# Quantizing the input of the gate and up products on GpSimd instead of ScalarE and VectorE, and a maximum over partitions by a TensorE transpose

## The chip, the cores and the metric

The kernel runs on one core of a Trainium2 chip. Its metric is the device time of one execution in microseconds (us). The core has a matrix engine (TensorE, PE in the rows, PEld for its weight loads), three engines for elementwise work (VectorE or DVE, ScalarE or ACT, GpSimd or POOL) and SyncE (SP), which starts transfers. The engines have a queue each and wait for one another on semaphores. SBUF is the working memory of 128 partitions, PSUM the memory of eight banks that TensorE writes.

## The reference, cut to what matters

A token mixer and an attention layer with an MLP give `h` for 16 batches of 333 tokens and 256 features. The change lies in the last layer:

```
def _act_fake_quant(x, clip_factor):
    scale = sigmoid(clip_factor) * max(abs(x)) / 127
    return clip(round(x / scale), -128, 127) * scale

xq   = _act_fake_quant(layernorm(h), clip_x)             # one scale for all 16 batches
gate = einsum('bsh,ih->bsi', xq, quantized(w_gate))      # 256 -> 704
up   = einsum('bsh,ih->bsi', xq, quantized(w_up))
hid  = _act_fake_quant(silu(gate) * up, clip_down)       # again one scale for all
out  = h + einsum('bsi,hi->bsh', hid, quantized(w_down))
```

Both scales need the largest absolute value of the whole tensor, so each is a barrier: nothing behind it starts before the last batch in front of it is done.

## The kernel before, in words

Tokens of a batch lie on partitions in three tiles (128, 128, 77). A planned pipeline (`layers`, with an order written out for each engine) handles mixer, attention and MLP of all 16 batches, two in flight. It ends with every batch's `h2` in SBUF, the mean `mv2` and the reciprocal deviation `r2` of each token, and `zmax`, a largest absolute normalized value for each partition and batch. Everything named below comes after it.

**First barrier.** VectorE reduces `zmax` to one column `sc[:, 0:1]` (L1277). GpSimd's `across()` (L1417) makes the largest over partitions, `sc[:, 1:2]`, with `partition_all_reduce`. VectorE goes on at L1279: scales, `za` and `zb` (factor and offset of each token, one column for each batch and tile).

**Gate and up stage.** Batches go in pairs, 0 to 7. For a batch, `over_step` on ScalarE computes `zy = za * h2 + zb` in three instructions of 256 columns (L965); `round_z` on VectorE rounds by adding and subtracting 1.5 * 2^23 (L1294, f32 to bf16) and clips to 127 and -128 (L1296, bf16); `turn_zi` on TensorE transposes `zi` in six pieces into a PSUM bank (L765); `copy_xq` on ScalarE copies them to `xq` (L972). `zy`, `zi` have a buffer for each of the two batches of a pair.
The pair's products are 11 units (`NU`), `gated` on each engine: TensorE makes four products for gate and up into two of six banks (L782), ScalarE the silu (L984), VectorE the product of both (L1309). Unit u uses bank pair u % 3, so TensorE waits until VectorE has finished the unit three before. VectorE also takes largest absolute values (`largest`, L1300) after unit 5 and after unit 10. Work for the next pair is put between the units: `over_step` at units 0 and 3, `round_z` at 2 and 5, `turn_zi` at 5 and 8, `copy_xq` at 6 and 9:

```
OVER_AT, ROUND_AT, TURN_AT, COPY_AT = (0, 3), (2, 5), (5, 8), (6, 9)
```

For pair 0 it all runs before the first unit. Each engine works its queue in order: a `turn_zi` that waits for `zi` holds every unit behind it.

**Second barrier.** The same again for the hidden values: VectorE reduces `hmax` (L1321), GpSimd's second `across()`, VectorE's L1323 and after.

**Down stage.** ScalarE scales and rounds the hidden values (L995, L996, L1000), VectorE clips (L1330, L1334), TensorE multiplies (L798, L800), VectorE scales the result to `otmp` (L1342, L1344), GpSimd adds `h2` into `outbuf` (L1428, L1429), and SyncE stores it (L485, L487). `otmp` and `outbuf` have two buffers each, for even and odd batches: VectorE's `rescale` waits for GpSimd's addition of two batches before, GpSimd's addition for the transfer of two batches before.

Of the kernel before, what the change touches and what calls it, by code (L numbers as in the profile page):

```python
# [7 lines left out]
ALU = mybir.AluOpType  # L8
ACT = mybir.ActivationFunctionType
AX = mybir.AxisListType  # L10

P = 128
B = 16
# [8 lines left out]
TILES = 3  # L22
# [9 lines left out]
QMAX = 127.0  # L32
MAGIC = 1.5 * 2.0 ** 23
# [5 lines left out]
OVER_AT, ROUND_AT, TURN_AT, COPY_AT = (0, 3), (2, 5), (5, 8), (6, 9)  # L39
# [26 lines left out]
def fusion_layer(nc, A, out):  # L66
    ctx = ExitStack()
    with ctx:
# [3 lines left out]
        def sem(name):  # L72
            return ctx.enter_context(nc.semaphore(name))


        ident = sb("ident", [P, P])
# [261 lines left out]
        zy_ready = sem("zy_ready")  # L338
        zr_ready = sem("zr_ready")
# [16 lines left out]
        amax_ready = sem("amax_ready")  # L356
        x_ready = [sem(f"x_ready{s}") for s in SLOTS]
# [135 lines left out]
        def _(pe):  # L493
# [291 lines left out]

            for b in SLOTS:
                turn_zi(0, 0, b)
            pair_loop(pe, gated)

# [17 lines left out]
        def _(act):  # L807
# [166 lines left out]
            def gated(i, par, more):  # L974
                for u in range(NU):
                    if more and u in OVER_AT:
                        over_step(i + 1, OVER_AT.index(u))
                    if more and u in COPY_AT:
                        copy_xq(i + 1, 1 - par, COPY_AT.index(u))
                    n = i * NU + u  # L980
                    act.wait_ge(gu_done, n + 1)
                    act.wait_ge(hidn_ready, n + (u < 2))
                    a = FC if u == NU - 1 else u % FC
                    a_(sg[u % 3], PS[2 * (u % 3)][:, 0:T], ACT.Silu, scale=c12[:, 0, a:a + 1]).then_inc(silu_ready, 1)  # L984
# [21 lines left out]
        def _(dve):  # L1006
# [271 lines left out]
            dve.wait_ge(amax_ready, 1)  # L1278
            tt(sc[:, 2:3], sc[:, 1:2], sigc[:, 0:1], ALU.mult).then_inc(zscale_ready, 1)  # L1279
# [23 lines left out]
            def gated(i, par, more):  # L1303
                for u in range(NU):
                    if more and u in ROUND_AT:
                        round_z(i + 1, ROUND_AT.index(u))
# [15 lines left out]
            dve.wait_ge(amax_ready, 2)  # L1322
            tt(sc[:, 4:5], sc[:, 1:2], sigc[:, 1:2], ALU.mult).then_inc(zscale_ready, 1)  # L1323
# [34 lines left out]
        def _(pool):  # L1358
# [57 lines left out]
            def across():  # L1416
                g.partition_all_reduce(sc[:, 1:2], sc[:, 0:1], P, bass.bass_isa.ReduceOp.max).then_inc(amax_ready, 1)  # L1417

            pool.wait_ge(zmax_ready, 1)
            across()  # L1420
            pool.wait_ge(zmax_ready, 2)
            across()
# [59 lines left out]
```

## Time and profile before

| | |
|---|---|
| median of 3 runs | 1028.84 us (1028.31 to 1029.17) |
| the profiled execution | 1028.28 us |
| its span | 1025.4 us |
| busy: TensorE, VectorE, ScalarE, GpSimd | 895.3, 693.2, 472.0, 215.5 us |
| mean granted TensorE clock | 0.951 of full |
| planned pipeline ends, about | 845 us |
| gate and up stage | 856 to 954.5 us |
| down stage | 955 to 1025 us |

The span is that of the profiled execution, from its first to its last instruction; the execution's own time is 2.88 us longer. Times in the rows count from the span's start. A line number is that of the kernel's source before the change.

### The profile page before, as it was taken

The page shows a single profiled execution, that of the slowest core. Times are in us where ns is not written, and L with a number is a line of the kernel's source. Part 1 is how long each engine was busy: PE and PEld are TensorE (multiplying, and loading weights), DVE is VectorE, ACT ScalarE, POOL GpSimd, SP SyncE. Part 2 cuts the span into 40 slices and gives each one's busy share as a digit, 9 for nine tenths or more (in the row PEclk, how much of TensorE's full clock was granted, in tenths as well). Part 3 has the DMA queues.
Part 4 walks back from the last instruction along what each step waited for, and adds up shares of the span by engine and source line. Part 5 has one row for each costly group of instructions (what it writes and reads, how often), then busy time and mean ns, then how long its engine had stood idle before and what let it go on. Part 6 is the DMA issues. An engine that isn't in the chain of part 4 may idle for free.

```text
span 1025.4 us, 14668 instructions
## 1 busy us (share of the span) xinstructions
PE 895.3 (87%) x4844; PEld 632.9 (62%) x4844; DVE 693.2 (68%) x1700; ACT 472.0 (46%) x880; POOL 215.5 (21%) x213
## 2 busy tenths in 40 slices
PE   3789999999999999999999999999988565676585
PEld 3566767677777767676767777776656342333253
DVE  3777677766767676767776676767746335999575
ACT  1234353545444444445353544444433126877681
POOL 2212222213131312222221213131311000000077
PEclk9799999999999999999999999999979587999698
DMA  6500000000000000000000000000000000000023
GB/s 174 150 1 22 3 24 1 25 2 24 0 24 0 24 0 24 5 19 24 0 24 0 24 0 24 0 24 0 4 0 1 1 0 1 0 0 1 1 93 120
DMA packets 18138, 22.01 MB, mean 21 GB/s; under 512 B 2765, under 2 KB 14526, under 8 KB 18110
## 3 DMA queue, kind: packets, MB, share of 16 engines
q1 hardware_dynamic: 18110, 21.66, 7.3%
q8 instruction: 15, 0.25, 0.1%
q14 instruction: 13, 0.11, 0.0%
HBM read 16.20 MB, written 5.46 MB: 21 GB/s over the span
## 4 chain that ended last, share of the span: by engine, by line
issue 40%; PE 36%; DVE 11%; POOL 6%; SPq 2%; ACT 2%; DMA 2%; POOLq 0%; DVEq 0%; ACTq 0%
PE bank L731 12%; PE bank L720 11%; PE bank L615 5%; PE bank L556 2%; POOL arena L1395 2%; DVE arena L1080 2%; POOL arena L1383 2%; DVE arena L1255 1%; PE bank L601 1%; DVE arena L1228 1%; ACT arena L932 1%; DMA out<-wts 1%; POOL wts L1429 1%; PE bank L660 1%; DVE arena L1177 1%
## 5 line engine op out<-in xcount | busy, mean ns | idle before, releaser
L1383 POOL TENSOR_TENSOR arena<-arena,poolc 128x3 f32<-128x3 f32 (+1 forms) x48 | 38.7, 807 | 494.8 <-DVE arena L1092 494.8
L731 PE MATMUL bank<-wts,arena 128*128 128x256 f32 (+1 forms) x576 | 129.5, 379 | 0.7 <-ACT arena L939 0.7
L615 PE MATMUL bank<-arena,wts 128*128 128x333 f32 x384 | 119.3, 446 | 1.5 <-DVE arena L1158 0.8
L720 PE MATMUL bank<-arena,wts 128*128 128x333 f32 x384 | 113.3, 451 | 2.4 <-ACT arena L932 1.2
L731 PEld LDWEIGHTS bank<-wts,arena 128*128 128x128 f32 (+1 forms) x576 | 100.0, 176 | 24.0 <-issue 1.2
L642 PE MATMUL bank<-wts,arena 128*128 128x256 f32 x384 | 96.7, 396 | 8.8 <-DVE arena L1211 8.8
L720 PEld LDWEIGHTS bank<-arena,wts 128*128 128x128 f32 x384 | 72.2, 191 | 43.3 <-ACT arena L932 10.7
L642 PEld LDWEIGHTS bank<-wts,arena 128*128 128x128 f32 x384 | 72.0, 194 | 34.1 <-DVE arena L1211 15.8
L615 PEld LDWEIGHTS bank<-arena,wts 128*128 128x128 f32 x384 | 71.3, 190 | 30.6 <-DVE arena L1158 1.3
L1243 DVE TENSOR_TENSOR h<-bank,arena 128x256 f32 (+3 forms) x48 | 17.3, 416 | 94.7 <-PE bank L731 94.7
L939 ACT ACTIVATE arena<-bank,b1c 128x333 f32<-128x333 f32 x96 | 51.2, 534 | 39.0 <-PE bank L720 39.0
L570 PE MATMUL bank<-wts,arena 128*128 128x256 f32 x256 | 63.9, 395 | 3.0 <-ACT arena L837 3.0
L782 PE MATMUL bank<-wts,wgT 128*128 128x333 bf16 (+1 forms) x192 | 40.9, 315 | 29.3 <-DVE arena L1309 28.3
L857 ACT ACTIVATE arena<-bank,cols 128x333 f32<-128x333 f32 x32 | 18.4, 626 | 99.3 <-PE bank L601 99.3
L1236 DVE SCALAR_TENSOR_TENSOR arena<-arena 128x666 f32<-128x666 f32 x48 | 40.6, 846 | 24.5 <-ACT arena L939 24.5
L570 PEld LDWEIGHTS bank<-wts,arena 128*128 128x128 f32 x256 | 49.2, 197 | 11.7 <-ACT arena L837 3.4
L984 ACT ACTIVATE wts<-bank,c 128x333 f32<-128x333 f32 x88 | 45.1, 537 | 22.3 <-PE bank L782 21.8
L798 PE MATMUL bank<-wdT,wts 128*128 128x256 bf16 (+1 forms) x240 | 39.5, 302 | 16.8 <-DVE wts L1334 16.8
L1217 DVE SCALAR_TENSOR_TENSOR arena<-arena,bank 128x256 f32<-128x256 f32 x48 | 20.2, 476 | 49.9 <-PE bank L642 49.9
L1309 DVE SCALAR_TENSOR_TENSOR arena<-bank,c,wts 128x333 f32 (+1 forms) x88 | 46.0, 557 | 11.2 <-ACT wts L984 10.1
L1110 DVE RECIPROCAL arena<-arena 128x512 f32<-128x512 f32 x16 | 53.4, 3340 | 0.0
L946 ACT ACTIVATE arena<-arena 128x666 f32<-128x666 f32 x48 | 36.2, 753 | 35.9 <-DVE arena L1236 35.9
(177 smaller groups left out, 1745.1 us busy)
## 6 DMA issues: line engine op xcount, KB each, us to landing
arena<-in_x SPq DMA_DIRECT2D x32, 256.0 KB, 3.5
out<-wts SPq DMA_DIRECT2D x16, 256.0 KB
wts<-in_W SPq DMA_DIRECT2D x2, 768.0 KB, 9.6
arena<-in_txt SPq DMA_DIRECT2D x16, 77.0 KB
out<-wts SPq DMA_DIRECT2D x16, 77.0 KB
arena<-in_w_down SPq DMA_DIRECT2D x1, 704.0 KB, 8.0
arena<-in_w_gate SPq DMA_DIRECT2D x1, 640.0 KB, 7.5
arena<-in_w_up SPq DMA_DIRECT2D x1, 640.0 KB, 6.8
```

Of the source, the lines that this page charges most:

```text
L570: last = mm(bank[:, c * L:(c + 1) * L], src[:, st, c * P:(c + 1) * P], ew[:, st, :], start=(st == 0), stop=(st == 1))
L615: last = mm(bk[b][:, 0:T], W[:, k, m * P:(m + 1) * P], w.xn[:, k, 0:T], start=(k == 0), stop=(k == KC - 1))
L642: last = mm(bk[b][:, (t % 2) * D:(t % 2 + 1) * D], a[:, k, t * P:(t + 1) * P], W[:, k, :], start=(k == 0), stop=(k == KC - 1))
L720: last = mm(bk[(m + 2) % 3][:, 0:T], W1[:, k, m * P:(m + 1) * P], w.xn2[:, k, 0:T], start=(k == 0), stop=(k == KC - 1))
L731: last = mm(bk[2 - t][0:n, 0:D], w.hid[:, k, t0:t0 + n], W2[:, k, :], start=(k == 0), stop=(k == MC - 1), skip_group_check=True)
L782: last = mm(bank[rows, 0:T], w_[:, k, a * P:min(FF, (a + 1) * P)], xq[par][b][:, k, 0:T], start=(k == 0), stop=(k == KC - 1))
L939: a_(w.hid[:, m, :], bk[(m + 2) % 3][:, 0:T], ACT.Identity, bias=b1c[:, m:m + 1]).then_inc(hl_ready, 1)
L984: a_(sg[u % 3], PS[2 * (u % 3)][:, 0:T], ACT.Silu, scale=c12[:, 0, a:a + 1]).then_inc(silu_ready, 1)
L1110: v.reciprocal(tq, tq).then_inc(tqr_ready, 1)
L1236: stt(hh, hh, 0.01, hh, ALU.mult, ALU.max).then_inc(lk_ready, 1)
L1309: stt(hidden[:, i, u, :], PS[2 * (u % 3) + 1][:, 0:T], c12[:, 1, a:a + 1], sg[u % 3], ALU.mult, ALU.mult).then_inc(hidn_ready, 1)
L1383: g.tensor_tensor(w.rs[:, 0, 0:n], w.pw[:, 0, 0:n], poolc[:, 0:n], ALU.pow).then_inc(sem_r, 1)
```

## The change

On GpSimd, `across()` is gone. Instead, once VectorE has rounded the two batches of pair 0, GpSimd does scaling, rounding and clipping for batches 2 to 15 in a loop, in the same buffers `zy` and `zi`. It waits only for its own earlier steps and for the transposes of the batch two before. ScalarE's `over_step` and VectorE's `round_z` stay for pair 0 alone. The largest value over partitions is now made by TensorE, which transposes the column `sc[:, 0:1]`, spread over 128 columns, into PSUM bank 6 in float32, and VectorE, which reduces the 128 columns of each partition.

```diff
+            def across(n):
+                pe.wait_ge(zmax_ready, n)
+                nc.tensor.transpose(PS[6][:, 0:P], sc[:, 0:1].to_broadcast([P, P]), ident[:]).then_inc(amax_ready, 1)
+
+            across(1)
             for b in SLOTS:
                 turn_zi(0, 0, b)
             pair_loop(pe, gated)
+            across(2)
...
             def gated(i, par, more):
                 for u in range(NU):
-                    if more and u in OVER_AT:
-                        over_step(i + 1, OVER_AT.index(u))
                     if more and u in COPY_AT:
                         copy_xq(i + 1, 1 - par, COPY_AT.index(u))
...
             dve.wait_ge(amax_ready, 1)
+            v.tensor_reduce(sc[:, 1:2], PS[6][:, 0:P], AX.X, ALU.max).then_inc(across_ready, 1)
+            dve.wait_ge(across_ready, 1)
             tt(sc[:, 2:3], sc[:, 1:2], sigc[:, 0:1], ALU.mult).then_inc(zscale_ready, 1)
...
             def gated(i, par, more):
                 for u in range(NU):
-                    if more and u in ROUND_AT:
-                        round_z(i + 1, ROUND_AT.index(u))
                     a = FC if u == NU - 1 else u % FC
...
             dve.wait_ge(amax_ready, 2)
+            v.tensor_reduce(sc[:, 1:2], PS[6][:, 0:P], AX.X, ALU.max).then_inc(across_ready, 1)
+            dve.wait_ge(across_ready, 2)
             tt(sc[:, 4:5], sc[:, 1:2], sigc[:, 1:2], ALU.mult).then_inc(zscale_ready, 1)
...
-            def across():
-                g.partition_all_reduce(sc[:, 1:2], sc[:, 0:1], P, bass.bass_isa.ReduceOp.max).then_inc(amax_ready, 1)
-
-            pool.wait_ge(zmax_ready, 1)
-            across()
-            pool.wait_ge(zmax_ready, 2)
-            across()
+            pool.wait_ge(zi_ready, 2)
+            for j in range(2, B):
+                b = j % 2
+                pool.wait_ge(zr_ready, j + 1)
+                for t in range(TILES):
+                    n = j * TILES + t
+                    last = g.tensor_scalar(zy[b][:, t, :], h2[:, j, t, :], za[:, n:n + 1], zb[:, n:n + 1], ALU.mult, ALU.add)
+                last.then_inc(zyp_ready, 1)
+                pool.wait_ge(zyp_ready, j - 1)
+                pool.wait_ge(zt_done, j + 1)
+                g.tensor_scalar(zi[b], zy[b], MAGIC, MAGIC, ALU.add, ALU.subtract).then_inc(zr_ready, 1)
+                pool.wait_ge(zr_ready, j + 3)
+                g.tensor_scalar(zi[b], zi[b], QMAX, -QMAX - 1.0, ALU.min, ALU.max).then_inc(zi_ready, 1)
```

## Rows read from the trace of the kernel before

**Rows 1.** The page's first line and its busy times by engine.

```profile
span 1025.4 us, 14668 instructions
...
PE 895.3 (87%) x4844; PEld 632.9 (62%) x4844; DVE 693.2 (68%) x1700; ACT 472.0 (46%) x880; POOL 215.5 (21%) x213
```

**Rows 2.** Windows, one pair: stretch, its length, busy us of each engine, granted clock, DMA.

```profile
869.00:881.00 12.00, 8.24 (x60) 4.47 (x60) 11.07 (x17) 9.48 (x19) 0.00 (x0) 1.00 0.00 0
```

**Rows 3.** Timeline, VectorE, pair 1: start, us, engine, line, operation, count [idle before].

```profile
869.80 2.23 DVE L1300 TENSOR_REDUCE hmax<-arena  x1
...
872.89 0.56 DVE L1294 TENSOR_SCALAR wts<-wts 128x768 bf16<-128x768 f32 x1
...
880.38 1.26 DVE L1309 SCALAR_TENSOR_TENSOR arena<-bank,c,wts 128x333 f32 x2 [0.58 <-ACT wts L984]
881.78 2.23 DVE L1300 TENSOR_REDUCE hmax<-arena  x1
```

**Rows 4.** Timeline, VectorE, the last pair.

```profile
941.47 2.23 DVE L1300 TENSOR_REDUCE hmax<-arena 128x1 f32<-128x1998 f32 x1
...
945.59 1.70 DVE L1309 SCALAR_TENSOR_TENSOR arena<-bank,c,wts 128x333 f32<-128x333 f32 x3 [0.47 <-ACT wts L984]
...
950.96 1.26 DVE L1309 SCALAR_TENSOR_TENSOR arena<-bank,c,wts 128x333 f32<-128x333 f32 x2 [0.47 <-ACT wts L984]
952.26 2.23 DVE L1300 TENSOR_REDUCE hmax<-arena 128x1 f32<-128x1998 f32 x1
```

**Rows 5.** Timeline around the first barrier, to the end of batch 1's clipping.

```profile
845.50 0.17 DVE L1277 TENSOR_REDUCE sc<-zmax 128x1 f32<-128x16 f32 x1
848.85 0.38 POOL L1417 PARTITION_ALL_REDUCE sc<-sc  x1 [5.61 <-issue]
849.26 0.16 DVE L1279 TENSOR_TENSOR sc<-sc,sigc 128x1 f32<-128x1 f32 x1 [3.58 <-POOL sc L1417]
...
854.12 0.36 DVE L1296 TENSOR_SCALAR wts<-wts 128x768 bf16<-128x768 bf16 x1
```

**Rows 6.** Timeline around the second barrier.

```profile
954.53 0.17 DVE L1321 TENSOR_REDUCE sc<-hmax 128x1 f32<-128x16 f32 x1
...
955.18 0.16 DVE L1323 TENSOR_TENSOR sc<-sc,sigc 128x1 f32<-128x1 f32 x1 [0.48 <-POOL sc L1417]
```

**Rows 7.** GpSimd's sequencer, two lines: count, ns min/median/max, first and last start.

```profile
L1417 POOLq MODIFY_POOL_CONFIG  x2: 11/11/11, 843.2 to 843.2; - x2
...
L1428 POOLq MODIFY_POOL_CONFIG  x16: 11/11/11, 968.6 to 1018.4; - x16
```

**Rows 8.** Timeline, TensorE: transposes, and a unit of the last pair.

```profile
819.79 1.37 PE L601 MATMUL bank<-ident,arena 128*128 128x128 f32 x6 [5.05 <-DVE arena L1228]
...
876.18 0.51 PE L765 MATMUL bank<-identb,wts 128*128 128x128 bf16 x6
876.65 0.46 PE L782 MATMUL bank<-wts,wgT 128*128 128x333 bf16 x2
...
949.61 0.46 PE L782 MATMUL bank<-wts,wgT 128*128 128x333 bf16 x2 [1.53 <-DVE arena L1309]
```

**Rows 9.** Timeline, GpSimd, additions of the down stage.

```profile
975.35 1.26 POOL L1428 TENSOR_TENSOR wts<-wts,h 128x512 f32<-128x512 f32 x1 [20.20 <-issue]
...
993.52 2.45 POOL L1428 TENSOR_TENSOR wts<-wts,h 128x512 f32<-128x512 f32 x1 [0.90 <-DMA out<-wts]
...
1000.27 2.38 POOL L1428 TENSOR_TENSOR wts<-wts,h 128x512 f32<-128x512 f32 x1 [0.91 <-DMA out<-wts]
```

**Rows 10.** GpSimd's instructions by line: count, ns min/median/max, first and last start, shape.

```profile
L1373 POOL MEMSET arena<- x1: 742/742/742, 1.8 to 1.8; 128x768 f32 x1
...
L1404 POOL TENSOR_TENSOR arena<-arena x16: 1545/2089/2092, 45.1 to 770.6; 128x768 f32<-128x768 f32 x16
...
L1400 POOL TENSOR_TENSOR arena<-arena x16: 192/194/327, 43.0 to 746.9; 128x3 f32<-128x3 f32 x16
...
L1395 POOL TENSOR_TENSOR arena<-arena,poolc x16: 1320/1320/1341, 41.4 to 745.2; 128x6 f32<-128x6 f32 x16
```

More of the change, by code:

```diff
@@ L338, in fusion_layer @@
         zy_ready = sem("zy_ready")
+        zyp_ready = sem("zyp_ready")
         zr_ready = sem("zr_ready")
@@ L356, in fusion_layer @@
         amax_ready = sem("amax_ready")
+        across_ready = sem("across_ready")
         x_ready = [sem(f"x_ready{s}") for s in SLOTS]
```

## Prediction

> **What bounds the kernel now.** I read the page's head first [rows 1], then the windows by stage, VectorE's (DVE's) own timeline through the gate and up products, the handovers around them, and last GpSimd's timeline and the chain of waits in the down product. TensorE is busy 87% of the 1025.4 us [rows 1], but that is mostly the first 840, which the change doesn't touch.
>
> In the gate and up stage VectorE is the bound: busy 11.07 of 12.00 us for one pair of batches, TensorE 8.24 at full clock [rows 2]. Pairs follow each other at 11.98 us (reduce of 869.80 to that of 881.78). Within one the DVE does eleven gated products, two large reductions and twice a rounding and a clipping (0.56 us and, from the end of the prologue, 0.36) [rows 3, 5]. It sits idle little: 0.58 us at unit 9, where three PSUM bank pairs are not enough to hide the path product, silu, gated product [rows 3]. The last pair has no next batch to prepare and shows the stage without this work: 10.79 us from reduce to reduce (941.47 to 952.26), with a new hole of 0.47 us at unit 3, which the rounding had filled before [rows 4]. So the removed 2 x (0.56 + 0.36) = 1.84 us of DVE work is worth 11.98 - 10.79 = 1.2 at the most.
>
> In the down stage the chain that ended last runs from 975.35 us through GpSimd's additions and the output transfers without a break: even additions start 6.75 us apart (993.52, 1000.27), each at once behind an output DMA, and the DVE's rescale waits for GpSimd [rows 9]. GpSimd is the bound there, and it starts late: its sequencer switches the pool configuration at 968.6, right after the first batch is ready, and the first addition starts at 975.35, 6.75 us later [rows 7, 9].
>
> **The change, part by part.**
>
> *First maximum over partitions.* Before: the DVE's reduction ends at 845.67, the all-reduce starts only at 848.85, 5.65 us after the configuration switch of 843.2, and the DVE goes on at 849.26: 3.59 us [rows 5, 7]. After: one f32 transpose, a reduction over 128 columns of PSUM, two handovers. Six f32 transposes took 1.37 us at the low clock, a lone one with its weight load at most 0.55; the reduction 0.3 (between 0.17 for 16 columns and the products on PSUM), handovers 0.05 each: about 1.0 [rows 5, 8]. **Gain 2.55**, bounds 2.2 to 2.8.
>
> *Second maximum.* Before: 954.70 to 955.18, 0.48 us, since the library was already there [rows 6]. After: the same 1.0. **Loss 0.5**, nothing hides it: ScalarE's scaling of the hidden values waits behind it.
>
> *The two transposes on TensorE's queue* delay nothing else: behind the first stand pair 0's transposes, behind the second the down product, and both wait for results of the same maximum.
>
> *Work taken from ACT and DVE in pairs 0 to 6.* A looped pair becomes the last pair's 10.79, plus 0.47 for the six transposes that TensorE still does before unit 5 (876.18 to the next product), plus about 0.25 of register work that looped pairs show and the last doesn't: 11.5 against 11.98 [rows 3, 4, 8]. Six pairs give 3.0. Pair 0 gives 1.6: there ScalarE's scaling stood in front of the first silu and of the fourth, at the low clock. **Gain 4.6 if GpSimd keeps up**, bounds 3.0 (nothing in pair 0) and 8.4 (1.2 in each of seven).
>
> *What GpSimd now has to do for a batch.* Three scalings of 256 columns with two column operands, one rounding of 768 (add, subtract, f32 to bf16), one clipping of 768 (min, max, bf16 to bf16), with two waits on its own semaphores. It does this for 14 batches in a row, and the pair's budget is 11.5 us, so 5.7 for a batch. Before shows no such instruction on GpSimd. Floor: its memset, a plain write of 768 columns, 0.74 us [rows 10]; all work at that rate is 2.4 us a batch. The nearest computing row is the addition of 768 columns, 1.545 us at best; with 0.20 us fixed (a 3-column product) that is 1.76 ns a column [rows 10]. One such pass for each instruction: 3 x 0.65 + 2 x 1.55 + 0.2 = 5.2 us a batch, just hidden. But these instructions apply two operators each, and GpSimd's time depends on the operator: pow takes 1.32 us for 6 columns, a product 0.19 for 3 [rows 10], so a software loop is doing the arithmetic. I price an operator as a pass. A product with a sum can be one step, so the scalings stay at one pass, 0.65. Add then subtract cannot be fused, since the rounding between them is the point, and min then max neither; both also convert bf16, of which no row exists: two passes, 0.20 + 768 x 3.51 ns = 2.90 each. **P = 3 x 0.65 + 2 x 2.90 + 0.2 = 8.0 us a batch.** With two passes everywhere it is 9.3; with a third for the conversion in the rounding, 10.6.
>
> At 8.0 GpSimd sets the stage, 16 us for a pair. The sum along its chain: it may start when the DVE has finished batch 1 (854.12 + 0.36, less the 2.55 gained: 851.9) [rows 5]. Fourteen batches end at 851.9 + 14 P. Behind the last stand TensorE's queue and so the whole of units 8 to 10 of pair 6: transposes 0.47, product to gated product 1.35 (949.61 to 950.96), three gated products at about 0.58, a reduction 2.23, together 5.8, and then pair 7, 10.8 [rows 4, 8]. So the stage ends at 868.5 + 14 P = **980.5**, against 954.5 [rows 6]: **+26.0**. The DVE's removed work then buys nothing. TensorE's transposes for batch 2i + 2 stand before unit 5 of the running pair and those for 2i + 3 before unit 8, so it is TensorE that waits, and everything queued behind it.
>
> *What goes with the all-reduce.* With no other library in the program, the switch before the first output addition should have no loading behind it: 6.75 us earlier on the chain that ended last [rows 7, 9]. The Trainium skill says so too (GPSIMD Engine Reference, Instruction dispatch): the first call into a freshly loaded kernel library costs about 6 us that no row shows as busy; the trace agrees, with 5.65 and 6.75. **Gain 6.75**, bounds 0 (the scalings or the additions bring a switch of their own) and 9.5: an addition takes 2.45 us beside the DVE's clipping against 1.26 alone [rows 9], and an earlier GpSimd could have its additions fall elsewhere in some of the six later pairs; the 2.75 beyond 6.75 is an estimate, a bit over two of those 1.2 us stretches.
>
> *Sum.* +26.0 + 0.5 - 6.75 = +19.75 on the profiled execution's 1028.28, since the first maximum is already in the 851.9; that is 1048.0. The median of the runs lies 0.56 above: **1048.6, say 1049 us**. The break-even is P = (954.5 + 6.75 - 0.5 - 868.5) / 14 = 6.6; each microsecond of P beyond is worth 14.
>
> **The rivals.**
>
> *A: GpSimd keeps up (P under 5.7).* Speaks for it: one pass an instruction gives 5.2, and one input tensor is read instead of two. Against: two operators each, margin 0.5 us. Then 2.55 + 4.6 - 0.5 + 6.75 = 13.4 us faster: **1015.4**, and 1012.7 with the full 9.5. The Trainium skill takes this side (GPSIMD Engine Reference, Engine selection): one-input elementwise work runs at roughly one element a cycle there; by it a batch would be an estimated 3 us (one column at 1.2 GHz is 0.83 ns). It also warns that GpSimd is the wrong engine for ordinary elementwise work. No row here shows a one-input computing instruction on GpSimd.
>
> *B: the operators are dearer than a pass (P over 9.3).* For: pow, at (1.32 - 0.20) / 6 = 0.19 us a column [rows 10]. Against: add, subtract, min and max are as simple as the addition, whose whole pass with two inputs costs 1.76 ns a column. From **1067** at 9.3 to 1085 at 10.6; the two-slot buffer would have TensorE waiting with a falling clock as well.
>
> *C: as forecast, but a configuration switch still loads before the additions.* The switch is in the program at each addition, sixteen times, also where nothing is loaded [rows 7], so its presence tells nothing. **1055.4**.
>
> *D: between (P 5.7 to 6.8)*: 1016 to 1031.
>
> **How the numbers follow.** Forecast (P 6.8 to 9.3, no reload) 0.44; C 0.13; B 0.16; A 0.20; D 0.07, of which 0.03 lies within the 0.2% (2.1 us) that a measurement can tell. So faster 0.24, same 0.03, slower 0.73. The likeliest case's own range is 1032 to 1067. The cases have both signs, and to leave out no more than 2 in 10 the range must take in A: 1013 to 1072.
>
> **What the profile after would show.** GpSimd's five instructions a batch: their mean durations are the test, and their sum against 5.7 and 8.0; if they run back to back from about 852 us for 112 us, with TensorE idle before the transposes and the DVE at (11.07 - 1.84) / 16 = 58%, the forecast holds. If GpSimd shows waits on the transposes, A holds, and reductions stand 11.5 us apart. The first maximum: 1.0 us from reduction to product. The first output addition within 0.3 us of the first rescale shows the loading gone. Wrong would make it: a rounding at 1.5 us or less, a DVE slowed by GpSimd's reads, or a TensorE whose clock falls in the longer waits, which would lengthen pair 7 and the start of the down stage.

## The result: faster, where slower was forecast

The changed kernel takes 1022.21 us (median of four runs, 1021.39 to 1023.48) against 1028.69 for the kernel before on the same chip (1028.31 to 1029.17). The ratio is 0.993, with a 95% interval of 0.9915 to 0.9945. The forecast was 1049 us and slower. The time lies in the range (1013 to 1072), but the sign was wrong. The rival that happened is A: GpSimd keeps up.

The profiled execution took 1023.03 us, its span 1021.2. The head of its page, beside [rows 1], shows GpSimd 75.6 us busier and ScalarE 18.6 us less.

```profile
span 1021.2 us, 14544 instructions
...
PE 899.6 (88%) x4846; PEld 637.2 (62%) x4846; DVE 686.1 (67%) x1674; ACT 453.4 (44%) x838; POOL 291.1 (29%) x281
```

GpSimd's instructions from 853 to 932 us of the changed kernel, grouped by line and shape (count, then busy us and mean ns, then idle time before them):

```profile
L1434 POOL TENSOR_SCALAR wts<-wts 128x768 bf16<-128x768 f32 x14 | 38.9, 2780 | 1.2
L1430 POOL TENSOR_SCALAR wts<-h,za,zb 128x256 f32<-128x256 f32 x42 | 23.0, 560 | 10.0 <-DVE wts L1304 8.7
L1436 POOL TENSOR_SCALAR wts<-wts 128x768 bf16<-128x768 bf16 x14 | 11.6, 828 | 1.2
```

This is the disputed price. The rounding (L1434) takes 2.78 us, where 2.90 had been put down for it. The clipping (L1436) takes 0.83 where 2.90 had been put down too. The timeline gives the period of a batch:

```profile
859.29 1.64 POOL L1430 TENSOR_SCALAR wts<-h,za,zb 128x256 f32<-128x256 f32 x3
861.02 2.78 POOL L1434 TENSOR_SCALAR wts<-wts 128x768 bf16<-128x768 f32 x1
863.89 0.83 POOL L1436 TENSOR_SCALAR wts<-wts 128x768 bf16<-128x768 bf16 x1
864.82 1.64 POOL L1430 TENSOR_SCALAR wts<-h,za,zb 128x256 f32<-128x256 f32 x3
```

From 859.29 to 864.82 is P = 5.53 us. Half a pair of the other engines is 5.72, as VectorE's timeline shows (beside [rows 3]). One sign of rival A did not appear: GpSimd doesn't wait for the transposes. It runs back to back from 853.74 to 931.03 us, because it starts late and is only 0.19 us a batch quicker than its budget; and TensorE waits for it only once, 2.6 us in pair 0. VectorE's timeline:

```profile
869.72 2.23 DVE L1308 TENSOR_REDUCE hmax<-arena  x1
...
879.76 1.26 DVE L1315 SCALAR_TENSOR_TENSOR arena<-bank,c,wts 128x333 f32 x2 [0.57 <-ACT wts L990]
881.16 2.23 DVE L1308 TENSOR_REDUCE hmax<-arena  x1
```

881.16 less 869.72 is 11.44, against 11.98 in [rows 3]. The largest value over partitions, beside [rows 5], takes 0.89 us from the end of the reduction (847.34 + 0.17) to the product at 848.40, instead of 3.59:

```profile
847.34 0.17 DVE L1283 TENSOR_REDUCE sc<-zmax 128x1 f32<-128x16 f32 x1
...
847.56 0.47 PE L790 MATMUL bank<-ident,sc 128*128 128x128 f32 x1 [6.22 <-DVE sc L1283]
848.07 0.29 DVE L1285 TENSOR_REDUCE sc<-bank 128x1 f32<-128x128 f32 x1 [0.57 <-PE bank L790]
848.40 0.16 DVE L1287 TENSOR_TENSOR sc<-sc,sigc 128x1 f32<-128x1 f32 x1
```

Stage by stage, for the two profiled executions, from the starts of the rows named (us):

| stretch | before | after | difference |
|---|---|---|---|
| span's start to the reduction of `zmax` | 845.50 | 847.34 | +1.84 |
| first maximum, end of reduction to product | 3.59 | 0.89 | -2.70 |
| product to second large reduction of pair 0 | 20.54 | 21.32 | +0.78 |
| six pairs behind it | 71.67 | 68.33 | -3.34 |
| last pair, reduction to reduction | 10.79 | 10.98 | +0.19 |
| second maximum | 0.48 | 0.90 | +0.42 |
| product to the span's end | 70.22 | 68.83 | -1.39 |

The first row is taken as no effect: no instruction in it is changed, and it ended anywhere between 845.50 and 849.96 in the fourteen profiled executions of this study. Without it the sum is -6.0 us, as the medians say (-6.5).

So three questions were left. Is P really the term on which the sign hung? Why did pair 0 lose 0.8 us where a gain of 1.6 stood? And why was the loading of the library, 6.75 us on the chain that ended last, worth only 1.4?

### The profile page after: what moved, and what is told of

Read it like the earlier page. It is cut to its first block and busy times, and to the rows that moved or that the text cites. A ratio compares the mean times of both kernels' runs of the same rounds, so it can differ in the third digit from the quotient of the medians.

```text
span 1021.2 us, 14544 instructions
## 1 busy us (share of the span) xinstructions
PE 899.6 (88%) x4846; PEld 637.2 (62%) x4846; DVE 686.1 (67%) x1674; ACT 453.4 (44%) x838; POOL 291.1 (29%) x281
## 5 line engine op out<-in xcount | busy, mean ns | idle before, releaser
L617 PE MATMUL bank<-arena,wts 128*128 128x333 f32 x384 | 120.0, 448 | 1.5 <-DVE arena L1164 0.8
L722 PE MATMUL bank<-arena,wts 128*128 128x333 f32 x384 | 115.4, 457 | 2.3 <-ACT arena L940 1.2
L784 PE MATMUL bank<-wts,wgT 128*128 128x333 bf16 (+1 forms) x192 | 43.6, 333 | 23.4 <-DVE arena L1315 22.4
L1223 DVE SCALAR_TENSOR_TENSOR arena<-arena,bank 128x256 f32<-128x256 f32 x48 | 20.2, 476 | 49.3 <-PE bank L644 49.3
L1403 POOL TENSOR_TENSOR arena<-arena,poolc 128x6 f32<-128x6 f32 x16 | 21.2, 1325 | 109.5 <-DVE arena L1096 109.5
```

The lines of the kernel that those rows point to most:

```text
L617: last = mm(bk[b][:, 0:T], W[:, k, m * P:(m + 1) * P], w.xn[:, k, 0:T], start=(k == 0), stop=(k == KC - 1))
L722: last = mm(bk[(m + 2) % 3][:, 0:T], W1[:, k, m * P:(m + 1) * P], w.xn2[:, k, 0:T], start=(k == 0), stop=(k == KC - 1))
L784: last = mm(bank[rows, 0:T], w_[:, k, a * P:min(FF, (a + 1) * P)], xq[par][b][:, k, 0:T], start=(k == 0), stop=(k == KC - 1))
```

## The experiments

Twelve kernels ran. A table at the end of this section lists them all; its stages are read in the same way as above, each from one profiled execution. Each ratio is to runs of the kernel before on the same chip.

**One half of the change at a time.** First the kernel before with TensorE's maximum alone; ScalarE and VectorE still quantize.

```diff
-            def across():
-                g.partition_all_reduce(sc[:, 1:2], sc[:, 0:1], P, bass.bass_isa.ReduceOp.max).then_inc(amax_ready, 1)
...
+            def across(n):
+                pe.wait_ge(zmax_ready, n)
+                nc.tensor.transpose(PS[6][:, 0:P], sc[:, 0:1].to_broadcast([P, P]), ident[:]).then_inc(amax_ready, 1)
```

> The kernel before with only the two maxima over partitions moved to TensorE; ScalarE and VectorE keep the scaling, rounding and clipping. Both theories: first barrier 0.89 us instead of 3.59, second 0.90 instead of 0.48, pairs 11.98 us apart as before. Theory (the loading in front of the first output addition was mostly absorbed, because the down stage soon returns to a rhythm of 6.7 us a pair that GpSimd, VectorE's clipping and the output transfer make among them): the first addition starts 6.7 us earlier against the start of the stage, the stage ends only 1 to 2 us earlier, in all 3 to 4.5 us faster than before, about 1025. Rival (the prediction's own step: the loading counts in full): 9 us faster, about 1019.7.

1024.34 us, ratio 0.9943 (0.9926 to 0.9961): as expected. By the ratios about four fifths of what the whole change gains comes from this half, though the intervals are wide beside it. Of its stages, the first maximum is again 0.89 us, and the down stage (66.52 us) 3.7 shorter than before; why not all of that need be the loading, see batch 2 below. One of its pairs (pair 1) took 12.87 us, with a granted clock of 0.60 from 870 to 874 us; the others 11.98.

Then the kernel after with its two maxima put back to `partition_all_reduce`, GpSimd quantizing:

```diff
-            def across(n):
-                pe.wait_ge(zmax_ready, n)
-                nc.tensor.transpose(PS[6][:, 0:P], sc[:, 0:1].to_broadcast([P, P]), ident[:]).then_inc(amax_ready, 1)
...
+            def across():
+                g.partition_all_reduce(sc[:, 1:2], sc[:, 0:1], P, bass.bass_isa.ReduceOp.max).then_inc(amax_ready, 1)
```

> The changed kernel with the all-reduce kept on GpSimd for both maxima. Theory: the pairs are 11.44 us apart as in the changed kernel (3.3 us gained over six pairs); the first barrier costs 3.6 us again; and GpSimd, which has loaded the all-reduce's library, has to load once more before its first scaling, which then starts about 6.5 us later than in the changed kernel, so TensorE's hold in pair 0 grows from 3.0 to 7 us or more. In all 1026 to 1030 us, no gain to speak of. Rival (the scaling needs no library, so only the additions load again): first scaling right behind batch 1's clipping, about 1025.

1029.57 us, ratio 1.0003 (0.9992 to 1.0014). GpSimd's quantizing alone gains nothing, although its pairs are 11.44 apart too. What it wins in the pairs (3.3 us), pair 0 loses (3.13). The timeline of GpSimd at the start of this kernel shows a part of why:

```profile
849.33 0.38 POOL L1415 PARTITION_ALL_REDUCE sc<-sc  x1 [5.60 <-issue]
...
856.63 1.64 POOL L1425 TENSOR_SCALAR wts<-h,za,zb 128x256 f32<-128x256 f32 x3 [6.91 <-PE bank L767]
```

Between the all-reduce and the first scaling lies a second loading of 6.9 us, this time back to the ordinary instructions: GpSimd's configuration switch stands at 849.7. The row puts the idle time down to TensorE, but the first scaling waits by program only for VectorE's last clipping of pair 0, which ended at 854.98, and GpSimd starts 1.65 us after that, in the kernel after 0.12. Most of the loading is thus hidden behind the quantizing of pair 0: counted from the product, GpSimd starts 1.5 us later than in the kernel after, not 6.5 as expected. TensorE waits 4.2 us for it, in two holds of which the longer is 3.3, not 7 or more, against 2.6; and the granted clock is 0.58 from 16 to 22 us behind the product, against 0.72. The expected time came true, the size of its cause did not. By the ratios the halves alone give -5.9 and +0.3 us and together -7.2; the 1.6 us by which they would help each other are within the intervals. What the profiles show is pair 0: +3.13 in this kernel, +0.78 in the kernel after.

**The price that decides.** The rounding done twice for each batch, the first time in place.

```diff
+                g.tensor_scalar(zy[b], zy[b], MAGIC, MAGIC, ALU.add, ALU.subtract).then_inc(zm_ready, 1)
+                pool.wait_ge(zm_ready, j - 1)
                 g.tensor_scalar(zi[b], zy[b], MAGIC, MAGIC, ALU.add, ALU.subtract).then_inc(zr_ready, 1)
```

> The changed kernel with GpSimd's rounding done twice for each batch (the result is the same, since a rounded value stays as it is), so a batch takes 5.53 + 2.8 + 0.1 = 8.4 us instead of 5.53. If the prediction's chain for a GpSimd that sets the stage holds (start of GpSimd + 14 batches + 16.6 to 16.8 us behind the last), the gate and up stage ends at 853.7 + 14 x 8.4 + 16.7 = 988 us against 951.3, and the execution takes 1058 to 1060 us. Rival (the double buffers hide part of it): under 1050.

1057.73 us, of a single execution. Its timeline of VectorE, at the end of the gate and up stage, then that of TensorE in the middle of it:

```profile
985.60 2.23 DVE L1309 TENSOR_REDUCE hmax<-arena 128x1 f32<-128x1998 f32 x1
987.87 0.17 DVE L1328 TENSOR_REDUCE sc<-hmax 128x1 f32<-128x16 f32 x1
```

```profile
902.80 0.82 PE L768 MATMUL bank<-identb,wts 128*128 128x128 bf16 x6 [4.87 <-POOL wts L1439]
```

P is 8.38 us here. The forecast's chain puts the end of the stage at 868.5 + 14 P = 985.8; this kernel reaches the reduction of `hmax` at 987.9; of the 2.1 us between them 0.6 is its later start (846.11 us for the reduction of `zmax`, against 845.50), and the rest lies behind GpSimd's last batch: 18.0 us, where the forecast had 16.6, with TensorE's first products at 0.76 instead of 0.46. Pairs are 16.77 apart, twice 8.38. So the chain was right, and a P of 8 would have given the forecast's time within a few microseconds: for 8.38 the forecast's own sum gives about 1054, and 1057.7 was measured. For the sign, what was wrong is P.

**Pair 0.** TensorE's timeline of the kernel after, where pair 0's unit 8 stands behind the transposes of batch 3 (L767):

```profile
861.70 0.45 PE L784 MATMUL bank<-wts,wuT 128*128 128x333 bf16 x2
864.77 0.51 PE L767 MATMUL bank<-identb,wts 128*128 128x128 bf16 x6 [2.63 <-POOL wts L1436]
865.12 0.45 PE L784 MATMUL bank<-wts,wgT 128*128 128x333 bf16 x2
...
865.70 0.77 PE L784 MATMUL bank<-wts,wgT 128*128 128x333 bf16 x2
866.26 0.76 PE L784 MATMUL bank<-wts,wuT 128*128 128x333 bf16 x2
```

Pair 0 wants both batches of pair 1 within its own 11 units, but GpSimd starts only at 853.74 and has the second at 863.89 + 0.83 = 864.72. TensorE is held for 2.6 us. Then its granted clock falls: two products take 0.77 instead of 0.46, up to 868.9 us (the clock is 1.00 from 862 to 866 us in the kernel before and 0.96 here; from 866 to 890 it is 1.00 and 0.94). The experiment gives batch 2 back to ScalarE and VectorE, so that GpSimd begins with batch 3:

```diff
+            over_step(1, 0)
...
+            round_z(1, 0)
...
-            pool.wait_ge(zi_ready, 2)
-            for j in range(2, B):
+            for j in range(3, B):
...
```

> The changed kernel, but batch 2 is still scaled by ScalarE and rounded and clipped by VectorE, behind the two of pair 0 and before the first unit; GpSimd scales batch 3 meanwhile and does the rest from there. Theory (pair 0 loses 2 to 3 us because TensorE's transposes of batch 3, in front of unit 8, wait for GpSimd's second batch, and the clock falls behind that hold): batch 3 is ready 3 us earlier, TensorE's gap of 2.97 us in pair 0 goes, pair 0 ends 2 to 3 us earlier, 1019 to 1020.5 us. Rival (pair 0 is slow for its low clock at the start alone, hold or no hold): no change, 1022.

1017.65 us, ratio 0.989 (0.9875 to 0.9906): more than expected. TensorE runs through (its timeline, the same place):

```profile
861.09 0.50 PE L767 MATMUL bank<-identb,wts 128*128 128x128 bf16 x6
861.45 0.46 PE L784 MATMUL bank<-wts,wgT 128*128 128x333 bf16 x2
```

Pair 0 comes to 19.06 us, which is 1.48 under the kernel before: the 1.6 that the forecast had put down. But the hold and the falling clock are two things. The kernels with four output buffers and with four ways of rounding (both below) leave this order of work alone, and TensorE is held in them as well (1.4 and 2.4 us); but its clock stays at 1.00 from 16 to 22 us behind the product, and pair 0 takes 20.39 and 20.40. In the second of them:

```profile
864.42 0.51 PE L767 MATMUL bank<-identb,wts 128*128 128x128 bf16 x6 [2.37 <-POOL wts L1443]
...
865.33 0.45 PE L784 MATMUL bank<-wts,wgT 128*128 128x333 bf16 x2
```

So a hold was not always followed by a fall, and a fall came without a hold too (pair 1 of the kernel with the maximum alone, above). That the hold causes the fall is not shown. As an estimate from these rows, of the 2.26 us against the kernel after the hold accounts for some 1.3 (20.40 less 19.06), and the other 0.9 goes with the fall (21.32 less 20.40).

The last pair is back to 10.79. The remaining 2 us are in the down stage (66.77 against 68.83), and this edit doesn't touch it. There TensorE's full clock was granted earlier in this execution (from 10 to 15 us behind the product 0.87, against 0.50 in the kernel after), and the second batch's rescale starts 14.5 us behind the product instead of 16.5. Over all kernels it starts 14.5 to 17.0 us behind it, and the kernels with an early one have a short down stage. What makes the clock rise earlier or later is open; it accounts for part of the differences between single profiles.

**The rounding in two cheaper instructions.** A multiply and add, then an add and multiply, for one add and subtract:

```diff
-                g.tensor_scalar(zi[b], zy[b], MAGIC, MAGIC, ALU.add, ALU.subtract).then_inc(zr_ready, 1)
+                g.tensor_scalar(zy[b], zy[b], 1.0, MAGIC, ALU.mult, ALU.add).then_inc(zm_ready, 1)
+                pool.wait_ge(zm_ready, j - 1)
+                g.tensor_scalar(zi[b], zy[b], -MAGIC, 1.0, ALU.add, ALU.mult).then_inc(zr_ready, 1)
```

> The changed kernel with GpSimd's rounding in two instructions of the pairs of operators of which the trace shows quick ones: times 1.0 plus 1.5 * 2^23 in float32 in place, then minus that times 1.0 into bf16. Theory (the price hangs on the pair of operators: 1.6 us for 768 columns of product and sum, 0.83 for min and max, 2.78 for add and subtract): about 1.3 us or less for each of the two, no more than 2.6 together against 2.78, and a batch takes under 5.3 us; the stage does not gain, since GpSimd is hidden from pair 1 on, but the hold in pair 0 gets shorter by what two batches save. Rival (an operator costs what it costs, so two instructions of two operators cost twice 2.78): a batch takes 8.4 us and the execution about 1058.

1017.76 us in a single execution. The groups by shape show both instructions at the quick price:

```profile
L1435 POOL TENSOR_SCALAR wts<-wts 128x768 f32<-128x768 f32 x14 | 11.6, 831 | 11.0 <-PE bank L768 10.2
L1437 POOL TENSOR_SCALAR wts<-wts 128x768 bf16<-128x768 f32 x14 | 11.6, 831 | 1.2
```

Twice 0.83 is 1.66 us for what took 2.78, with the same types of input and output. So neither the conversion to bf16 nor the two operators by themselves make the 2.78; the pair of operators does. GpSimd now waits for the transposes (10.2 us), as rival A had said it would, and TensorE is no longer held in pair 0. Pair 0 comes to 20.27 all the same, because its full clock came later in this execution: from 6 to 14 us behind the product the granted clock is 0.57, against 0.73 in the kernel with batch 2 given back.

Is it the subtraction? One kernel with four ways of writing the same rounding, each for some of the batches:

```diff
-                g.tensor_scalar(zi[b], zy[b], MAGIC, MAGIC, ALU.add, ALU.subtract).then_inc(zr_ready, 1)
+                if j < 6:
+                    g.tensor_scalar(zi[b], zy[b], MAGIC, -MAGIC, ALU.add, ALU.add).then_inc(zr_ready, 1)
+                elif j < 9:
+                    g.tensor_scalar(zi[b], zy[b], -MAGIC, -MAGIC, ALU.subtract, ALU.add).then_inc(zr_ready, 1)
+                elif j < 12:
+                    g.tensor_scalar(zi[b], zy[b], -MAGIC, MAGIC, ALU.subtract, ALU.subtract).then_inc(zr_ready, 1)
...
```

> The kernel after with the rounding of GpSimd written with four pairs of operators that compute the same: add/add for batches 2 to 5, subtract/add for 6 to 8, subtract/subtract for 9 to 11, add/subtract (as in after) for 12 to 15. Theory 1, that the subtraction as second operator is what costs (2.78 us against 0.83 for multiply/add, add/multiply and min/max): add/add and subtract/add take 0.83 us, subtract/subtract and add/subtract 2.78. Theory 2, that only certain pairings (multiply with add, min with max) have a quick form and every other pair is slow: all four take 2.78. Theory 3, that any subtraction is slow: only add/add takes 0.83. Which it is shows in the rows; the time itself should be 1016 to 1022, since the stage is hidden behind VectorE in any case and pair 0 gains up to 1 us with quick roundings in batches 2 and 3.

Its groups, in that order of the lines (L1435 add/add, L1437 subtract/add, L1439 subtract/subtract, L1441 add/subtract):

```profile
L1435 POOL TENSOR_SCALAR wts<-wts 128x768 bf16<-128x768 f32 x4 | 11.1, 2782 | 0.4
L1441 POOL TENSOR_SCALAR wts<-wts 128x768 bf16<-128x768 f32 x4 | 11.1, 2780 | 0.3
L1437 POOL TENSOR_SCALAR wts<-wts 128x768 bf16<-128x768 f32 x3 | 8.3, 2780 | 0.3
L1439 POOL TENSOR_SCALAR wts<-wts 128x768 bf16<-128x768 f32 x3 | 8.3, 2780 | 0.3
```

All are slow, add/add too. It isn't the subtraction: multiply/add, add/multiply and min/max have a quick form, and all four pairs of sums and differences tried here have not. In all four the input is f32 and the output bf16, the scalars are constants and the work is the same 768 columns. (Its single time, 1019.63 us, lies where expected.)

**The loading before the additions.** One `partition_all_reduce` of unused data behind GpSimd's last clipping, at about 930 us, brings the library back and nothing else:

```diff
+            g.partition_all_reduce(poolz[:, 1:2], poolz[:, 0:1], P, bass.bass_isa.ReduceOp.max).then_inc(zyp_ready, 1)
```

> The changed kernel with one more all-reduce on GpSimd, of a column that nobody uses, behind its last batch at about 931 us, where GpSimd has nothing to do; so the library has to be loaded again before the first output addition. Theory (absorbed): the first addition starts about 6.7 us later, the end comes 1 to 2 us later, 1023.2 to 1024.2 us. Rival (the loading counts in full): 1029 us.

1024.19 us, ratio 0.9945 (0.9927 to 0.9963). Two rows of GpSimd's timeline, the all-reduce and the first addition:

```profile
935.54 0.38 POOL L1437 PARTITION_ALL_REDUCE poolz<-poolz  x1 [5.69 <-issue]
...
972.15 1.26 POOL L1443 TENSOR_TENSOR wts<-wts,h 128x512 f32<-128x512 f32 x1 [36.23 <-issue]
```

The switch before that addition stands at 964.9, so the loading took 7.2 us. The first addition starts 21.0 us behind the down stage's product, as in the kernel before (20.2), against 13.7 in the kernel after. But the stage ends only 2.2 us later (71.01 against 68.83), with TensorE's clock rising alike in both. Seven microseconds on the chain that ended last are worth two here. The worth isn't one number: in the three profiles with two output buffers and no loading whose second rescale started earliest (14.5 to 14.6 us behind the product), the down stage took 65.6 to 66.8 us, 3.5 to 4.7 under the kernel before, and the times of the kernel with the maximum alone (5.3 us gained, 2.3 of them at the two maxima) leave 3.0 for it. Nowhere is it 6.75. Where does the rest go? The additions of the kernel after:

```profile
966.04 1.27 POOL L1442 TENSOR_TENSOR wts<-wts,h 128x512 f32<-128x512 f32 x1 [35.02 <-DVE wts L1352]
...
980.79 2.91 POOL L1442 TENSOR_TENSOR wts<-wts,h 128x512 f32<-128x512 f32 x1 [0.77 <-DVE wts L1352]
983.66 1.51 POOL L1443 TENSOR_TENSOR wts<-wts,h 77x256 f32<-77x256 f32 x1
985.13 1.27 POOL L1442 TENSOR_TENSOR wts<-wts,h 128x512 f32<-128x512 f32 x1
...
987.93 2.51 POOL L1442 TENSOR_TENSOR wts<-wts,h 128x512 f32<-128x512 f32 x1 [0.84 <-DMA out<-wts]
...
994.66 2.46 POOL L1442 TENSOR_TENSOR wts<-wts,h 128x512 f32<-128x512 f32 x1 [0.82 <-DMA out<-wts]
```

The first addition starts right behind the first rescale, so the loading is gone (DVE L1352 begins at 965.34 and takes 0.41). But at first there is nothing to add: the next batches come only with TensorE's still slow products. By the fourth pair the even additions are 6.7 us apart again (987.93, 994.66), the spacing of [rows 9], each stretched to 2.5 us beside VectorE's clipping and each behind an output transfer. The lead over the kernel before falls from 6.5 us at the first addition to 2.8 at the seventh and 1.3 at the last. VectorE's clippings are stretched in turn, from 1.21 us alone to 2.08 and 2.77:

```profile
963.55 1.21 DVE L1342 TENSOR_SCALAR wts<-wts 128x3663 bf16<-128x3663 bf16 x1
...
968.90 0.69 DVE L1350 TENSOR_TENSOR wts<-bank,sdrow 128x512 f32<-128x512 f32 x1 [3.15 <-PE bank L808]
...
976.84 2.77 DVE L1342 TENSOR_SCALAR wts<-wts 128x3663 bf16<-128x3663 bf16 x1
...
982.67 2.09 DVE L1342 TENSOR_SCALAR wts<-wts 128x3663 bf16<-128x3663 bf16 x1
```

Two kernels test this rhythm. The first leaves out the last clipping of the hidden values, and so part of the computation:

```diff
-                                ALU.min).then_inc(hi_ready, 1)
-                dve.wait_ge(hb_ready, i + 1)
-                dve.wait_ge(hi_ready, i + 1)
-                ts_(hq[par], hq[par], QMAX, -QMAX - 1.0, ALU.min, ALU.max).then_inc(hq_ready, 1)
+                                ALU.min).then_inc(hq_ready, 1)
...
```

TensorE waits for ScalarE's and VectorE's first parts instead.

> The changed kernel without the last clipping of the hidden values in the down stage (VectorE's instruction over all 11 units, 1.2 us alone and 2.1 beside GpSimd); TensorE waits for ScalarE's and VectorE's first parts instead. It leaves that clip out, nothing else. Theory (the down stage's rhythm of 6.7 us a pair comes from GpSimd's additions and this clipping, which stretch each other, with the output transfer behind): even additions take 2.0 us or less for the wide part instead of 2.4 to 2.9, and stand 5.3 to 5.8 us apart, the stage ends 4 to 6 us earlier, 1016 to 1018 us. Rival (the transfer and the additions alone make the rhythm): still 6 us or more apart, over 1019.

1014.1 us in a single execution, 2 to 4 below what was expected. The down stage is 60.31 us, and the pairs are 5.26 apart (additions at 978.21, 983.47 and 988.73 us, each 1.27 us). About 1 us of it is the start: the first rescale comes 11.2 us behind the product instead of 12.4.

The second keeps all work and gives the output four buffers instead of two, so that no addition waits for a transfer:

```diff
+        more_out = sb("more_out", [P, TILES + 1, D])
+        out_more = [sem(f"out_more{s}") for s in SLOTS]
...
-                    pool.wait_ge(out_done[b], i * 32 + 32)
+                    pool.wait_ge(dones[par][b], i * 16 + (32 - 16 * par))
...
```

> The changed kernel with four output buffers instead of two, so an addition waits for the transfer of four batches before. Theory (the loop is addition, stretched by VectorE's clipping, then transfer of the same buffer, then the next addition into it): the wait of 0.84 us before each even addition goes, pairs stand 5.9 to 6.1 us apart (GpSimd's own stretched time), and the stage ends 3 to 4 us earlier, 1018 to 1019.5 us. Rival (GpSimd and VectorE alone make the rhythm, and the transfer's wait only fills it): 6.7 us apart as before, 1022.

1019.0 us, ratio 0.9896 (0.9879 to 0.9914). The waits for transfers are gone and the stage is 64.75 us. Its additions (with L1452 for L1442):

```profile
978.69 2.91 POOL L1452 TENSOR_TENSOR wts<-wts,h 128x512 f32<-128x512 f32 x1 [0.77 <-DVE wts L1360]
...
984.96 1.27 POOL L1452 TENSOR_TENSOR more_out<-wts,h 128x512 f32<-128x512 f32 x1
...
991.35 2.90 POOL L1452 TENSOR_TENSOR wts<-wts,h 128x512 f32<-128x512 f32 x1 [0.77 <-DVE wts L1360]
```

Two pairs take 12.66 us, 6.33 each: not the 5.9 to 6.1 expected, since every second pair's clipping and addition still stretch each other, but 0.4 less than 6.7.

**Together.** First batch 2 given back and the two cheaper roundings:

> The kernel after with batch 2 quantized by ScalarE and VectorE and the cheaper rounding on GpSimd, with two output buffers as before. If GpSimd's 5.53 us a batch is hidden under the pair's budget of 5.72, a batch of 4.5 us gains nothing more once batch 2 is taken away from it: pairs 11.44 us apart as after, pair 0 as in e5 (19.1), a median of 1017 to 1018.2, within 0.1% of e5's 1017.65. The rival, that GpSimd's load stretches other engines' work in the pairs: pairs under 11.4 us apart and a median under 1016.5.

1019.4 us (1017.03 to 1020.92), ratio 0.9898 (0.9878 to 0.9918): above what was expected, and not to be told from batch 2 alone (0.989, 0.9875 to 0.9906). With pair 0 mended, faster work on GpSimd buys nothing, for it is hidden; pairs stay 11.44 apart.

Then all three edits:

> The kernel after with three things together: batch 2 of the input quantized by ScalarE and VectorE, as the batches before it; the rounding of GpSimd written with multiply and add in its second instruction's place as in e6; four output buffers as in e9. My theory (pair 0 loses through the latency of GpSimd's first batches, the down stage through additions and clippings that stretch each other and through the wait for an output buffer; the two places are apart, so the gains add): pair 0's second reduction about 19.0 us after the first product (after: 21.3), the down stage 64.5 to 66.5 us from its first product to the end of the span (after: 68.8), a median of 1014.5 to 1017. The rival, that both gains are one and the same (the lead of the PE clock in pair 0 is given back in the down stage, so they don't add): 1017.5 to 1019, as e5 and e9 alone.

1016.02 us (1014.52 to 1016.55), ratio 0.987 (0.9851 to 0.989), as expected. Pair 0 is 19.04 and the down stage 64.29 us (a little under the 64.5 to 66.5 expected): the gains are in two places and both appear. And the same with one slow rounding (add/add) in place of the two quick ones:

```diff
-                g.tensor_scalar(zy[b], zy[b], 1.0, MAGIC, ALU.mult, ALU.add).then_inc(zm_ready, 1)
-                pool.wait_ge(zm_ready, j - 2)
-                g.tensor_scalar(zi[b], zy[b], -MAGIC, 1.0, ALU.add, ALU.mult).then_inc(zr_ready, 1)
+                g.tensor_scalar(zi[b], zy[b], MAGIC, -MAGIC, ALU.add, ALU.add).then_inc(zr_ready, 1)
```

> The kernel e10_all with one rounding instruction (add, then add of the negative constant) in place of its two. By theory 1 or 3 a batch costs GpSimd 3.6 us, by theory 2 5.5 us as in after. Either is under the 5.72 us of half a pair, so if hidden work is worth nothing the time is that of e10_all: 1014.5 to 1017.5, pair 0's second reduction 19.0 us after the first product, pairs 11.44 apart. Only if GpSimd's load slowed the other engines would it be under 1014.

1014.44 us (1014.01 to 1015.09), ratio 0.9852 (0.9836 to 0.9868), at the lower edge of what was expected. It has the slow rounding and is no slower than the one with the quick roundings, which again shows a P of 5.5 fully hidden. Of the kernels that do all the work these two are the fastest of the study.

| kernel | us | ratio | pair 0 | looped pair | down stage |
|---|---|---|---|---|---|
| before | 1028.69 | | 20.54 | 11.98 | 70.22 |
| after | 1022.21 | 0.993 | 21.32 | 11.44 | 68.83 |
| maximum alone | 1024.34 | 0.9943 | 20.68 | 11.99 | 66.52 |
| GpSimd alone | 1029.57 | 1.0003 | 23.67 | 11.44 | 71.19 |
| loading back | 1024.19 | 0.9945 | 21.42 | 11.44 | 71.01 |
| rounding twice | 1057.73 | one run | 27.84 | 16.77 | 65.57 |
| batch 2 back | 1017.65 | 0.989 | 19.06 | 11.44 | 66.77 |
| cheaper rounding | 1017.76 | one run | 20.27 | 11.44 | 66.13 |
| four ways of rounding | 1019.63 | one run | 20.40 | 11.44 | 66.91 |
| no last clipping | 1014.1 | one run | 21.27 | 11.44 | 60.31 |
| four output buffers | 1019.0 | 0.9896 | 20.39 | 11.44 | 64.75 |
| batch 2, cheaper rounding | 1019.4 | 0.9898 | 19.31 | 11.44 | 67.89 |
| all three | 1016.02 | 0.987 | 19.04 | 11.44 | 64.29 |
| batch 2, four buffers | 1014.44 | 0.9852 | 19.06 | 11.44 | 62.25 |

## Why the prediction was wrong, point by point

**First maximum.** Gain 2.55 forecast, 2.70 measured. **Second maximum.** Loss 0.5 forecast, 0.42 measured. Both right, from [rows 5, 6, 8].

**Work taken from ScalarE and VectorE.** A looped pair at 11.5 was forecast and 11.44 measured; six pairs give 3.3 where 3.0 stood. Pair 0's gain of 1.6 appears (1.48) where batch 2 is given back, so that GpSimd isn't late. In the kernel after it was a loss of 0.78. The forecast asked whether GpSimd's rate suffices, 14 P against the stage, and not when its first two batches are done. The budget of a pair doesn't hold for pair 0: TensorE wants the second batch 8.4 us after GpSimd's start (853.74 to 862.15, where it stops), and GpSimd needs 11.0.

**GpSimd's batch: the step that failed.** The forecast priced an operator as a pass: "two passes, 0.20 + 768 x 3.51 ns = 2.90 each", for rounding and clipping alike. The rounding took 2.78, the clipping 0.83, a scaling 0.56 instead of 0.65. With them P is 5.53, not 8.0, and 2.07 of the 2.5 us between them are the clipping. That 2.90 came near the rounding's 2.78 is luck: multiply/add and add/multiply have two operators too and take 0.83. The argument that min then max "cannot be fused" had no row behind it. It took what the arithmetic needs for what the engine takes: the runs show quick and slow pairs of operators, three of the one (0.83 us) and four of the other (2.78), in no relation to what could be fused on paper. The addition with two inputs, 1.545 us at best [rows 10], which served as the price of one pass, was too dear for one. With the break-even at P = 6.6, this one term turned the sign: with the clipping at 2.90 and all else as measured, P would have been 7.6. Even the warning named the wrong instruction: a rounding at 1.5 us or less was to make the forecast wrong, and it was the clipping.

By the Trainium skill's rule for one-input work (GPSIMD Engine Reference, Engine selection), about one element a cycle, a batch was estimated at 3 us. The runs agree with it for the pairs that took 0.83 us for 768 columns, 1.08 ns a column. They don't for the sums and differences, at 3.6 ns a column, nor quite for the scalings, multiply/add with two column operands, at 0.56 us for 256 columns. By it the rounding's price too would have been missed.

**The chain behind P.** Right. With P at 8.38 the stage ended at 987.9 us, where the formula gives 985.8 (986.4 with the later start; the other 1.4 are behind GpSimd's last batch). This run also shows the transposes held by GpSimd, pairs of 2 P and the falling clock, which the forecast described.

**The loading.** It is gone, so rival C fell, by the sign that the forecast named: the first addition 0.3 us or less behind the first rescale. But "gain 6.75" was mis-sized. It measured 1.4 between before and after, 2.2 in the run that brings it back, and 3.0 by the times of the maximum alone. The lower bound had been set for another reason (a switch of its own); that the rhythm of additions, clippings and transfers takes an early start back was not thought of. A delay at the head of a chain counts in full only if everything behind it is on that chain at once, and here TensorE, still at its low clock, delivered the second batch's result only at 968.90.

**Rival A's time** of 1015.4 was 6.8 too low, and these two terms make it up: 6.75 - 1.39 for the loading and 1.6 + 0.78 for pair 0 are 7.7; the other terms (0.4) and the distance between the profiled stages and the medians (0.6) give 1.0 back. Once pair 0 and the output buffers are mended, the best kernel passes that time (1014.44) and the second comes near it (1016.02), but the buffers were no part of the rival.

**The chances.** A price with no row near it had been bounded at 5.2 and 10.6, on both sides of the break-even, but the value taken rested on a model of how a software loop would go about it. One pass each (5.2) was nearer to the truth than two, and its chance of 0.20 was too small for a model that no row supported. But 5.2 came near 5.53 by errors that cancel: it had the rounding 1.2 us too low, the clipping 0.7 and the three scalings together 0.3 too high.

## What to carry to other kernels

Where the sign of a change hangs on the price of an instruction that no row shows, that price deserves a wide spread of chances over both sides of the break-even, whatever model seems to explain it. Before work is moved to another engine, ask twice: does its rate keep up with the loop, and is its first result there in time for the first turn? A gain at the head of a chain is worth what is left of it behind the next shared resource: look for the rhythm (buffers, transfers, two engines that stretch each other) that the stage falls into, and price the gain against that.

## What the runs showed of the hardware

- On GpSimd the time of an instruction with two operators hangs on the pair: 768 columns took 0.83 us with multiply/add, add/multiply and min/max, and 2.78 with add/add, add/subtract, subtract/add and subtract/subtract. With two column operands, multiply/add took 0.56 for 256 columns. The types made no difference (f32 to f32 and f32 to bf16 both 2.78, and both 0.83). Two quick instructions beat a slow one, 1.66 against 2.78. Why is open.
- Going back from the library of `partition_all_reduce` to ordinary instructions costs a loading as well: 6.9 us before the first scaling and 7.2 before the first addition, beside 5.6 to 5.7 going there. What of it falls where GpSimd has nothing to do is hidden: of the 6.9 us, GpSimd's start shows 1.65 behind the clipping that it waited for.
- VectorE's clipping of 3663 bf16 columns and GpSimd's additions stretch each other: 1.21 us alone against up to 2.77, and 1.26 against up to 2.91. In the gate and up stage GpSimd was 95% busy (11.36 of 12 us) without any such cost: VectorE's products and reductions kept their durations.
